# The small steps between variance and reciprocal root: tensor_scalar or tensor_reduce on VectorE

## The diff under test

The two in-place `tensor_scalar` operations (mean times -1, variance plus EPS) become `tensor_reduce`: a negated maximum over one number, and a sum over the variance and a neighbouring number, which a GpSimd memset fills once with EPS. The results go to a new tile, `moment`. VectorE waits once, at the first layernorm, for that memset.

```diff
--- before.py
+++ after.py
@@ -439,7 +439,9 @@
         negmax = sb("negmax", [P, 2, HG * T], F32)
         rcol = sb("rcol", [P, T * HG], F32)
         bst = sb("bst", [P, 3, T, 6], F32)
-        mv = sb("mv", [P, 3, T, 2], F32)
+
+        mv = sb("mv", [P, 3, T, 3], F32)
+        moment = sb("moment", [P, 3, T, 2], F32)
         rs = sb("rs", [P, 3, T], F32)
         off = sb("off", [P, 3, T], F32)
         powers = sb("powers", [P, T], F32)
@@ -1046,11 +1048,14 @@
                     lo, hi = tiles[0], tiles[-1] + 1
                     dve.wait_ge(stat[ln], T * b + hi)
                     for t in tiles:
-                        nc.vector.bn_aggr(mv[:, ln - 1, t, :], bst[:, ln - 1, t, :]).then_inc(meanvar[ln], 1)
+                        nc.vector.bn_aggr(mv[:, ln - 1, t, 0:2], bst[:, ln - 1, t, :]).then_inc(meanvar[ln], 1)
                     dve.wait_ge(meanvar[ln], T * b + hi)
-                    mean, var = mv[:, ln - 1, lo:hi, 0], mv[:, ln - 1, lo:hi, 1]
-                    nc.vector.tensor_scalar(mean, mean, -1.0, None, ALU.mult).then_inc(moments[ln], 1)
-                    nc.vector.tensor_scalar(var, var, EPS, None, ALU.add).then_inc(moments[ln], 1)
+                    if ln == 1 and b == 0:
+                        dve.wait_ge(consts_made, 6)
+                    nc.vector.tensor_reduce(moment[:, ln - 1, lo:hi, 0:1], mv[:, ln - 1, lo:hi, 0:1], AX_X, ALU.max,
+                                            negate=True).then_inc(moments[ln], 1)
+                    nc.vector.tensor_reduce(moment[:, ln - 1, lo:hi, 1:2], mv[:, ln - 1, lo:hi, 1:3], AX_X,
+                                            ALU.add).then_inc(moments[ln], 1)
                 elif kind == "norm_lo":
                     _, ln, b, t = step
                     key = ("norm", ln, b, t)
@@ -1161,7 +1166,8 @@
             nc.gpsimd.memset(ones[:], 1.0).then_inc(consts_made, 1)
             nc.gpsimd.memset(powers[:], -0.5).then_inc(consts_made, 1)
             nc.gpsimd.memset(rcol[:], 1.0).then_inc(consts_made, 1)
-            pool.wait_ge(consts_made, 5)
+            nc.gpsimd.memset(mv[:, :, :, 2], EPS).then_inc(consts_made, 1)
+            pool.wait_ge(consts_made, 6)
 
             def do(kind, step):
                 if kind == "rstd":
@@ -1170,7 +1176,7 @@
                     n = rstd_count(ln, b, tiles[-1]) - (3 if ln == 2 else 2)
                     r = rs[:, ln - 1, lo:hi]
                     pool.wait_ge(moments[ln], 2 * chain_count(ln, b, tiles[-1]))
-                    nc.gpsimd.tensor_tensor(r, mv[:, ln - 1, lo:hi, 1], powers[:, lo:hi], ALU.pow).then_inc(rstd[ln], 1)
+                    nc.gpsimd.tensor_tensor(r, moment[:, ln - 1, lo:hi, 1], powers[:, lo:hi], ALU.pow).then_inc(rstd[ln], 1)
                     pool.wait_ge(rstd[ln], n + 1)
                     if ln == 2:
                         if b == 0:
@@ -1178,7 +1184,7 @@
                         nc.gpsimd.tensor_tensor(r, r, gate[:, b:b + 1], ALU.mult).then_inc(rstd[ln], 1)
                         pool.wait_ge(rstd[ln], n + 2)
 
-                    nc.gpsimd.tensor_tensor(off[:, ln - 1, lo:hi], mv[:, ln - 1, lo:hi, 0], r,
+                    nc.gpsimd.tensor_tensor(off[:, ln - 1, lo:hi], moment[:, ln - 1, lo:hi, 0], r,
                                             ALU.mult).then_inc(rstd[ln], 1)
                 elif kind == "add_bo":
                     _, b, t = step
```

## What the kernel has to compute

```python
def _layernorm(x, axis=-1, eps=1e-05):
    m = jnp.mean(x, axis=axis, keepdims=True)
    v = jnp.var(x, axis=axis, keepdims=True)
    return (x - m) / jnp.sqrt(v + eps)

x = x + _L0_attn_ref(_layernorm(x, axis=-1), L0_attn_Wv, L0_attn_bv, L0_attn_Wo, L0_attn_bo)
x = x + _L0_xattn_ref(ctx_2048, _layernorm(x, axis=-1), L0_xattn_b, itok_Bx1_68_817)
x = x + _L0_ffn_ref(_layernorm(x, axis=-1), L0_ffn_w_gate, L0_ffn_w_up, L0_ffn_w_down)
```

## Baseline

| | before |
|---|---|
| median time of 3 runs | 1755.95 us (1755.38 to 1758.74) |
| the profiled execution | 1754.26 us, span 1752.5 us |
| TensorE matmul (PE) busy | 1622.2 us, 93% |
| VectorE (DVE) busy | 1217.8 us, 69% |
| ScalarE (ACT) busy | 989.4 us, 56% |
| GpSimd (POOL) busy | 1150.0 us, 66% |
| window 420 to 640 us (220 us): PE, DVE, POOL busy | 212.16, 160.39, 158.23 us |
| chain that ended last, by engine | PE 71%, DVE 13%, issue 6%, POOL 4%, ACT 3% |
| PE score_a (L740) idle for DVE negmax (L1084) | 47.3 us |

### One profiled run, no edit

How to read it: one execution, slowest core, us unless ns; L and a number is a source line. 1 busy time by engine, 2 the same in 40 slices (tenths; PEclk the granted TensorE clock), 3 DMA queues, 4 the chain that set the end, 5 groups by cost and what they waited for, 6 DMA issues and landing times.

```text
span 1752.5 us, 34367 instructions
## 1 busy us (share of the span) xinstructions
PE 1622.2 (93%) x13184; PEld 873.8 (50%) x13184; DVE 1217.8 (69%) x2203; ACT 989.4 (56%) x1903; POOL 1150.0 (66%) x809
## 2 busy tenths in 40 slices
PE   4876999999999999999999999999999999999899
PEld 2232335564465545654455644655456544554366
DVE  4766668785777668686687867776686857867242
ACT  2573667446663566636674566735676366745532
POOL 0491688647793598917896477935989178955931
PEclk9786999999999999999999999999999999999999
DMA  6643152103412044111421034110441123210000
GB/s 167 163 130 93 20 108 68 48 16 55 123 34 52 9 75 120 45 31 29 105 78 45 17 55 124 33 53 8 75 120 46 31 32 79 72 44 16 1 13 25
DMA packets 109397, 107.84 MB, mean 62 GB/s; under 512 B 38297, under 2 KB 87833, under 8 KB 108209
## 3 DMA queue, kind: packets, MB, share of 16 engines
q1 hardware_dynamic: 105458, 103.80, 24.0%
q10 hardware_dynamic: 3776, 1.84, 0.8%
HBM read 46.58 MB, written 8.41 MB: 31 GB/s over the span
## 4 chain that ended last, share of the span: by engine, by line
PE 71%; DVE 13%; issue 6%; POOL 4%; ACT 3%; DMA 2%; ACTq 0%; SPq 0%; POOLq 0%; DVEq 0%
PE work L833 17%; PE score_a L740 11%; PE score_b L756 9%; PE work L851 7%; PE attn L768 6%; DVE negmax L1084 6%; PE attn L774 5%; PE work L816 4%; PE work L711 4%; PE work L788 4%; DVE work L1099 2%; ACT probs L940 2%; PE work L699 2%; POOL acc L1212 1%; DVE actT L1060 1%
## 5 line engine op out<-in xcount | busy, mean ns | idle before, releaser
L1084 DVE TENSOR_REDUCE negmax<-score_a 128x1 f32<-128x512 f32 x1024 | 674.3, 683 | 272.0 <-PE score_a L740 267.2
L940 ACT ACTIVATE probs<-score_b 128x512 f32<-128x512 f32 x1024 | 585.2, 597 | 318.6 <-PE score_b L756 297.1
L740 PE MATMUL score_a<-k_stack,q_stack 99*128 99x512 f16 (+1 forms) x1024 | 396.7, 395 | 64.8 <-DVE negmax L1084 47.3
L756 PE MATMUL score_b<-q_stack,k_stack 100*128 100x512 f16 (+1 forms) x1024 | 391.6, 386 | 26.7 <-ACT probs L940 22.9
L1195 POOL TENSOR_TENSOR acc<-probs 128x1024 f32<-128x1024 f32 x128 | 299.9, 2365 | 127.1 <-PE work L788 104.9
L1235 POOL TENSOR_TENSOR hid<-hraw,hid 128x256 f16<-128x256 f32 x192 | 128.9, 672 | 207.1 <-ACT hid L986 207.1
L1219 POOL TENSOR_TENSOR acc<-acc,probs 128x1024 f32<-128x1024 f32 x112 | 263.0, 2361 | 0.0
L1212 POOL TENSOR_TENSOR acc<-acc,probs 128x1024 f32<-128x1024 f32 x112 | 261.6, 2359 | 0.0
L740 PEld LDWEIGHTS score_a<-k_stack,q_stack 99*128 99x128 f16 (+1 forms) x1024 | 99.9, 98 | 271.4 <-DVE negmax L1084 156.3
L833 PE MATMUL work<-x3T,wg 128*128 128x256 f16 x1536 | 200.2, 273 | 4.3 <-DVE actT L1060 4.3
L833 PE MATMUL work<-x3T,wu 128*128 128x256 f16 x1536 | 199.5, 273 | 0.0
(11 more groups left out here) (82 smaller groups left out, 1713.1 us busy)
## 6 DMA issues: line engine op xcount, KB each, us to landing
k_stack<-pqT SPq DMA_DIRECT2D x192, 128.0 KB
q_stack<-pqT SPq DMA_DIRECT2D x84, 128.0 KB
xin<-in_x SPq DMA_DIRECT2D x32, 256.0 KB, 7.7
res<-in_x SPq DMA_DIRECT2D x8, 1024.0 KB, 5.3
v_ctx<-in_ctx SPq DMA_DIRECT2D x8, 1024.0 KB, 6.2
keyT<-in_ctx_kT SPq DMA_DIRECT2D x32, 256.0 KB, 3.1
out<-res SPq DMA_DIRECT2D x32, 256.0 KB, 2.3
q_stack<-actT SPq DMA_DIRECT2D x96, 64.0 KB
```

Of the source, the lines that this page charges most:

```text
L740: nc.tensor.matmul(score_a[:, n % 2, :], q_stack[0:K_MAX[x_], g, j, P * t:P * (t + 1)], k_stack[0:K_MAX[x_], g, j, :], start=True, stop=Tr ...
L756: nc.tensor.matmul(score_b[:, n % 2, :], k_stack[0:rows, g, j, P * kt:P * (kt + 1)], q_stack[0:rows, g, j, :], start=True, stop=True).then ...
L940: nc.scalar.activation(probs[:, kt, j, :], score_b[:, n % 2, :], ACT.Exp, scale=(1.0 / (SP_ * SP_ * DH ** 0.5), 1.0 / CA_SCORE)[x_]).then_ ...
L1084: nc.vector.tensor_reduce(negmax[:, g % 2, T * j + t:T * j + t + 1], score_a[:, n % 2, :], AX_X, ALU.max, negate=True).then_inc(max_done, 1)
```

## Expected

TensorE was taken to bound most of a batch, VectorE the third layernorm's rstd step. The gain, 1.8 + 6 x 1.4 = 10.2 us, less about 1 us, led to a forecast of 1746.8 us, range 1743 to 1753 us.

## Measured

The edit saved 0.67% of the run time.

| | before | after |
|---|---|---|
| median time | 1758.04 us (1755.38 to 1762.18, 5 runs) | 1745.13 us (1743.41 to 1746.66, 5 runs) |
| the profiled execution | 1754.26 us, span 1752.5 us | 1746.59 us, span 1744.8 us |
| ratio after to before | | 0.9933, 95% interval 0.9919 to 0.9948 |
| VectorE (DVE) busy | 1217.8 us | 1205.2 us |
| TensorE matmul (PE) busy | 1622.2 us | 1624.6 us |

The change made the kernel faster by 0.67%. Of 1758 us that is 11.8 us, and the interval runs from 9.1 to 14.2 us; the two medians are 12.9 us apart. Timed again on another occasion the same kernel took 1745.04 us against 1757.23, ratio 0.9935 (0.9912 to 0.9957).

A forecast was written before the change was run, and what follows sets the result against it.

The forecast's parts named there:

- The cause: Third layernorm's rstd step: two-number tensor_scalar waits while GpSimd runs an operation, reduces do not; 12.9 us off VectorE.
- the wait as that of the first of the two operations: Third layernorm's rstd step: L1052, mean times -1, has a mean of 963 ns and should cost 154 ns.
- 1.8 us in batch 0: TensorE's idle time in batch 0 while L1052 waits for GpSimd's pair of sums: 1.8 us to gain.
- 1.4 us in each of batches 1 to 6: TensorE's gaps of 0.83 us and, at the score_a after it, 0.59 us: 1.4 us to gain per batch.
- 1 us for GpSimd's later steps: GpSimd's rstd still comes after its own sums, so about 1 us of the advance is lost.
- The short wait of 0.3 us: Third layernorm's rstd steps: six VectorE waits of 0.3 us removed, adding little to the gain.
- Batch 6's wait: Last of the batches 1 to 6, third layernorm's rstd step: claimed to gain 1.4 us like the others.

## Looking back

### Why the prediction was right, and where its sum was off

The forecast was 1746.8 us, 9.2 us below the 1755.95 us of the kernel before; 1745.1 us was measured. The cause was forecast rightly. That the size came out so near is in part luck, since two of its terms were off by some 1.7 us each, in opposite directions.

**Cause: right, and shown.** The step was that tensor_scalar on two numbers waits while GpSimd runs an operation, and that a reduce does not. With the scalars the mean's operation on two tiles took 15.4 us, 16 instructions of 963 ns; with the reduces it takes 2.5 us, 16 of 155 ns. With the reduces turned back into tensor_scalar and everything else of the change kept, the mean was 963 ns again and the kernel took 1757.3 us beside 1756.6 before. With GpSimd's sums moved out of the way, the untouched scalar took 0.17 us in place of 1.71. With the scalar made on one number at a time, it took 0.15 us beside a running sum and the kernel 1746.2 us, against 1757.2. So the main cause of the gain is the end of VectorE's waits behind GpSimd's sums, seven of 1.6 us, which had held up the maxima that TensorE needs next.

That VectorE is not held up as a whole shows in batch 1 of before: `bn_aggr` took its 0.25 us at 472.37 us, and the tensor_scalar right behind it 1.71 us, both while these sums ran until 469.67 + 4.67 = 474.34 us:

```profile
469.67 4.67 POOL L1209 TENSOR_TENSOR probs<-probs 128x1024 f32<-128x1024 f32 x2
```

The Trainium skill, page "SBUF — State Buffer", section "Who interferes with whom", has this as an exclusive lock: VectorE and GpSimd share one pair of ports, tensor_scalar can take that pair in its two-port modes and then blocks behind a GpSimd instruction that was issued first, and tensor_reduce never does on this chip. The traces agree: beside a running sum the one took 1.71 us, the other 0.15 us. The Trainium skill's page "VectorE: DVE Perf Modes", section "Mode 2×_2P", gives the condition that separates the two scalar forms: operands in SBUF whose outermost dimension longer than one is even, or odd and equal for source and destination. The runs agree for two numbers (mean 963 ns) and for one number, which has no such dimension (149 ns); no run here tried an odd count above one.

**A wait for each half: not forecast.** The prediction spoke of the wait as that of the first of the two operations, mean times -1 (L1052). With the mean made by a reduce and the variance still by tensor_scalar, the wait moved to the latter (1.65 us in batch 1) and the kernel took 1756.5 us beside 1756.6: both operations had to go.

**Sizes by batch: two terms were off and offset each other.** The prediction read the gain off TensorE's idle gaps: 1.8 us in batch 0, 1.4 us in each of batches 1 to 6, less 1 us for GpSimd's later steps. The mark of a batch is here the start of the second `bn_aggr` pair of its third layernorm, just ahead of the long wait. From mark to mark the profiles show, in us:

| stretch | before | after | less |
|---|---|---|---|
| start to batch 0's mark | 266.67 | 269.72 | -3.05 |
| from batch 0's mark to batch 1's | 205.70 | 202.22 | 3.48 |
| from batch 1's to batch 6's (five waits) | 1020.83 | 1013.32 | 7.51 |
| from batch 6's to batch 7's | 187.92 | 188.17 | -0.25 |
| from batch 7's to the end | 71.38 | 71.37 | 0.01 |

- *The five steady batches* gave 1.5 us each, where 1.4 was forecast. That is the long wait (1.71 - 0.15 = 1.56 us) passed on nearly whole. The short wait of 0.3 us, at the first of the two steps of these batches, brought nothing: from that step's aggregate to the mark it is 4.63 us with it and without it. No loss to GpSimd's rstd appeared either; the transposes of the normalized rows (L699, now L701) follow the denominators' matmuls (L788, now L790) without a gap in both chains.
- *Batch 0* gave 3.48 us where 1.8 was forecast. The wait itself gave 1.65 us: TensorE's idle time fell from 1.81 to 0.16 us. Most of the rest is TensorE's granted clock. Before, it was 1.00 of 2.4 GHz up to the 1.81 us of idle time and 0.50, which is 1.2 GHz, from 272 to 274 us; after, with 0.16 us of idle time, it stayed at 1.00. So the 16 denominator matmuls took 3.06 us on the chain before and 1.85 us after, and the 8 transposes behind them 1.46 and 1.11 us: 1.21 + 0.35 = 1.56 us. The last 0.27 us come later in the batch and are not placed. Pieces of the chain, before and then after:

```profile
270.68 3.06 PE work L788 x16
273.74 1.46 PE work L699 x8
```

```profile
272.09 1.85 PE work L790 x16
273.94 1.11 PE work L701 x8
```

  The windows below are of before, then of after, at the same distance from the aggregate. Columns: stretch, us, busy us of PE, PE's weight loads, DVE, ACT and POOL (instructions), granted clock, DMA share, GB/s.

```profile
268.00:270.00 2.00, 0.52 (x2) 0.11 (x2) 2.00 (x5) 0.92 (x3) 1.64 (x3) 1.00 1.04 390
270.00:272.00 2.00, 2.00 (x15) 0.61 (x18) 2.00 (x5) 2.00 (x4) 0.00 (x0) 0.80 0.05 19
272.00:274.00 2.00, 2.00 (x13) 0.34 (x4) 0.62 (x2) 0.41 (x1) 0.17 (x1) 0.50 0.04 8
```

```profile
271.00:273.00 2.00, 2.00 (x16) 0.50 (x18) 2.00 (x4) 1.14 (x3) 1.65 (x3) 1.00 1.05 409
273.00:275.00 2.00, 2.00 (x21) 1.04 (x14) 1.78 (x3) 2.00 (x4) 0.95 (x1) 1.00 0.12 46
```

- *Batch 6's wait* gave nothing where 1.4 was forecast. The 1.55 us are won at first, as everywhere: the GpSimd sums that start 108.18 us behind the mark before start 106.62 us behind it after, and 1.53 us are left 140 us behind the mark. They are given back in the last batch's attention over the context, where the granted clock falls to 0.50 while TensorE waits for GpSimd and ScalarE. In a first place it falls in both kernels, but after it is still 0.50 over work that ran at a higher clock before: 16 matmuls with the values take 3.56 us in place of 2.32, which costs 1.24 us. In a second place, from 1640 to 1643 us, it falls only after, and 0.65 us more are gone; 0.1 us comes back later. Timeline of the first place and window of each place, before and then after (the windows cover about the same work; columns as above):

```profile
1635.66 2.32 PE L768 MATMUL attn<-probs,v_ctx 128*32 128x512 f32 x16
...
1636.00:1638.00 2.00, 2.00 (x17) 0.33 (x10) 0.00 (x0) 1.00 (x3) 2.00 (x2) 0.87 0.00 0
1648.75:1652.75 4.00, 3.78 (x27) 0.81 (x27) 0.00 (x0) 1.29 (x4) 3.93 (x4) 1.00 0.00 0
```

```profile
1626.19 3.56 PE L770 MATMUL attn<-probs,v_ctx 128*32 128x512 f32 x16
...
1626.50:1628.50 2.00, 2.00 (x12) 0.40 (x8) 0.00 (x0) 1.03 (x3) 2.00 (x2) 0.50 0.00 0
1640.50:1644.50 4.00, 4.00 (x25) 0.62 (x17) 0.00 (x0) 1.14 (x3) 2.72 (x3) 0.66 0.00 0
```

  With GpSimd's sums in their place, the same shows in each profile without the long wait: from batch 6's mark to batch 7's it is 188.17 and 188.28 us in the two profiles of after and 189.01 us with scalars on one number, against 187.92 us before, 187.91 us with the reduces turned back into scalars and 187.81 us with only the mean made by a reduce. What makes the clock fall at these places is not shown.

Behind the start, then, the profiles account for 3.48 + 7.51 - 0.25 = 10.7 us, where the prediction had 10.2 less 1. The term that was mis-sized is "1.8 us in batch 0, and in each of batches 1 to 6 ... 1.4 us": right for five of seven waits, half of the gain in batch 0, and no gain from the last. It counted idle time alone, and left out what the granted clock gives and takes. The 1 us taken off for GpSimd's later steps did not show either.

**Open: the start.** Of eight profiles, the four of kernels with a reduce in them reached the first mark at 268.9 to 272.0 us, the four without at 266.7 to 267.8 us. Were 3 us lost in every run, the gain would be 7.7 us, the difference of the two profiled spans; the timed runs give 9.1 us at least. Three things speak against a fixed price of the change. Up to 110 us, with the added memset, the added wait and the first reduces done, TensorE's matmuls start no later after than before; the lag opens between 110 and 120 us (1.6 us), where the granted clock is 0.66 after and 0.83 before, and with scalars on one number and no reduce at all the clock is 0.66 there too. With only the mean made by a reduce, the first mark came latest of all, at 272.0 us, and still the median of ten runs was that of before (1756.5 against 1756.6 us). And the profiled execution of before (1754.26 us) was faster than each of the five timed beside it, that of after (1746.59 us) the second slowest of its five. One thing speaks for it: with GpSimd's sums moved behind the rstd step, the kernel with the reduces was 2.9 us slower in the median than the one with the scalars, and in the two profiles its start was 2.3 us longer and the rest alike. Whether some part of the 3 us belongs to the change is not settled.

### What to carry to other kernels

A tiny instruction with a long mean time is a wait in disguise: 963 ns where its one-number form takes 154, ending as another engine's operation ends. When VectorE's tensor_scalar on data in SBUF stands beside long GpSimd work and ahead of something that TensorE needs, change its form (a reduce, or one number at a time: 12 or 11 us here), and change every such operation in the step, since the wait moves to the one that is left. Moving the GpSimd work instead also ends the wait, but it had its own reader, and cost 23 us.

### What the runs showed of the hardware

- A VectorE tensor_scalar on two numbers per partition waited out a running GpSimd addition (1.71 us); on one number it did not (0.15 us), nor did a reduce (0.15 us) or an aggregate (0.25 us).
- For 1 to 4 results per partition, a reduce costs what a tensor_scalar costs: 145 to 158 ns against 144 to 170 ns.
- An idle gap of 1.81 us on TensorE in batch 0 was followed by a granted clock of 0.50 from 272 to 274 us; with two numbers in a scalar operation (before, the scalars in the new tile, and the mean alone by a reduce) this showed in all three profiles, and without it (after, twice, and the one-number scalars) in none. In batches 1 to 6 of before the gaps were about 0.8 and 0.6 us (0.83 and 0.59 in batch 1), and the stage's clock stayed at 1.00. With GpSimd's sums put behind the rstd step TensorE waited 3.34 us in batch 1, and the granted clock was 0.50 from 483 to 486 us.
